# A transformer layer with attention and sparse experts on 8 cores: where routing, casts and late loads stand in the order of work

## The edit

Routing moves from head 13 to the first 26 of the 88 shared gate and up pairs, its steps dealt out between VectorE's products. The table of tokens by slot is no longer scattered through memory: VectorE builds one-hot matrices (lane in a slot chunk; chunk times token number) and 32 matmuls of 78 columns sum them up in one bank. The casts are dealt out anew: 10 instead of 14 ahead of attention, 7 beside each of the first 15 heads as before, 11 instead of none beside the last, 40 instead of 27 beside the shared gate and up products, 10 instead of 30 beside the shared down products. The shared expert's first two loads are issued at head 14 instead of behind attention's loop. In one-chunk blocks four of the next block's transposes and the hidden rows' stand ahead of the wait for the down weights, the rest behind down products. In the last block half of the output weights' transposes stand within a down product. In the last stage the first two token tiles take the output products first and the gathered rows last, loads of the shared rows stand ahead of the stores, and two of the attention loads are issued later. The scalar sigmoids of the routing weights move along.

```diff
+            x = [("x", b + 1, c, g) for c in range(BLOCKS[b + 1][2]) for g in range(4)] if b + 1 < NBLK else []
+            h = [("h", b, g) for g in range(3)] if b >= 0 and BLOCKS[b][2] == 1 else []
+
+            for key in x[:4] + h + x[4:]:
+                self.tp[key] = n
+                n += 1
...
+    stepc = ar(20480, 21760).bitcast(F32).rearrange("p (t c) -> p t c", c=NCHUNK + 1)
+    hotc = ar(21760, 23008).bitcast(F32).rearrange("p (t c) -> p t c", c=NCHUNK)
+    hott = [ar(23008 + i * 1248, 24256 + i * 1248).rearrange("p (t c) -> p t c", c=2 * NCHUNK) for i in range(2)]
+    hotl = [ar(25504, 27552), gstage[:, :]]
+    thrc = ar(27552, 27632).bitcast(F32)
+    iom = ar(27632, 27888).bitcast(F32)
+    tile16, upc, lane = [ar(27888 + i * 32, 27920 + i * 32).bitcast(F32) for i in range(3)]
+    tixf, tixg = ar(28000, 28078).bitcast(F32), ar(28078, 28156).bitcast(F32)
...
-            return t if j < 0 else []
+
+            return t[:4] if j < 0 else t[4:][len(t[4:]) * j // 3:len(t[4:]) * (j + 1) // 3]
...
-        NC0, NCA, NCB = 14, 7, 27
...
+        NC0, NCA, NCE, NCB = 10, 7, 11, 2
...
             if h == 14:
-
-                g.wait_ge(const_pool, 5)
-                g.dma_start(out=tok_d.rearrange("(p k) o -> p (k o)", p=128), in_=tix[:]).then_inc(tok_z, 16)
-                g.wait_ge(tok_z, 16)
-                g.wait_ge(rt_dve, RT_END)
-                for tc in range(TC):
-                    for sl in (slot1, slot2):
-                        g.indirect_dma_start(
-                            out=tok_d, out_offset=bass.IndirectOffsetOnAxis(ap=sl[:, tc:tc + 1], axis=0),
-                            in_=tokid[:, tc:tc + 1], in_offset=None).then_inc(tok_s, 16)
-                g.wait_ge(tok_s, 16 * 2 * TC)
-                with nc.allow_non_contiguous_dma(reason="one table of 23 KB"):
-                    g.dma_start(out=tix[:], in_=tok_d.rearrange("(k p) o -> p (k o)", p=128)).then_inc(tok_ld, 16)
-            if h == 15:
-                break
-            for i in range(NCA):
+                g.wait_ge(pv_done, 12 * NST)
+                load_shared(0)
+                load_shared(1)
+            for i in range(NCE if h == 15 else NCA):
                 cast_part(nx)
                 nx += 1
...
-        g.wait_ge(pv_done, 12 * NST)
-        for hc in range(HSC):
-            if hc >= 2:
-                g.wait_ge(mm, n.mm["su", hc - 2, 3] + 1)
-            g.dma_start(out=sgslot[hc % 2].rearrange("p (dc h) -> p dc h", dc=16),
-                        in_=swg_d[:, hc * 128:(hc + 1) * 128].rearrange("(dc p) h -> p dc h", p=128)
-                        ).then_inc(sg_ld[hc % 2], 16)
-            g.dma_start(out=suslot[hc % 2].rearrange("p (dc h) -> p dc h", dc=16),
-                        in_=swu_d[:, hc * 128:(hc + 1) * 128].rearrange("(dc p) h -> p dc h", p=128)
-                        ).then_inc(su_ld[hc % 2], 16)
+        for hc in range(2, HSC):
+            g.wait_ge(mm, n.mm["su", hc - 2, 3] + 1)
+            load_shared(hc)
             if hc == 12:
                 load_sd(0)
-            n2 = NC0 + NCA * (NH - 1) + (hc + 1) * NCB // HSC
-            while nx < n2:
+            for i in range(NCB):
                 cast_part(nx)
                 nx += 1
         load_sd(1)
...
-        g.wait_ge(tok_ld, 16)
+        g.wait_ge(rt_dve, RT_END)
...
-                g.wait_ge(comb, 3 * (tc - 2) + 2)
+                g.wait_ge(comb, 3 * (tc - 2) + (3 if tc < 4 else 2))
...
+        load_xs(2)
         s.wait_ge(tp_done, LAST_WO + 1)
-        for i in range(2, 5):
-            load_ap(i)
-            if i < 4:
-                load_xs(i)
+        load_ap(2)
+        load_xs(3)
         for tc in range(TC):
+            s.wait_ge(comb, 3 * tc + 3)
+            if tc + 2 < TC:
+                load_sh(tc + 2)
             for q in range(4):
                 bank_read(s, n.mm["o", tc, q])
             s.dma_start(out=out_d[tc * 128:(tc + 1) * 128, :], in_=xsum[tc % 4]).then_inc(out_st[tc % 4], 16)
             if 1 <= tc and tc + 3 < TC:
                 s.wait_ge(out_st[(tc - 1) % 4], 16 * ((tc - 1) // 4 + 1))
                 load_xs(tc + 3)
-            if tc + 2 < TC:
-                s.wait_ge(comb, 3 * tc + 3)
-                load_sh(tc + 2)
+            if tc in (2, 6):
+                load_ap(3 + (tc == 6))
...
-            if h == 13 and s == 4:
-
-                t.wait_ge(rt_dve, RT_MASK)
-                t.matmul(sg_bank("pos")[:, 0:128], tri[:], maskb, start=True, stop=True).then_inc(sg_mm, 1)
-                t.matmul(sg_bank("tot")[:, 0:128], ones_sq[:], maskb, start=True, stop=True).then_inc(sg_mm, 1)
...
+        def group6(i, ops, between=None):
 
             bank_free(t, i)
             last = len(ops) - 1
             for k, (w, x) in enumerate(ops):
+                if between and k == 6:
+                    between()
                 m = t.matmul(bank(i)[:, 0:x.shape[1]], w, x, start=(k == 0), stop=(k == last))
             m.then_inc(mm, 1)
...
+                if (hc, p) == (0, 3):
+
+                    t.wait_ge(rt_dve, RT_MASK)
+                    t.matmul(sg_bank("pos")[:, 0:128], tri[:], maskb, start=True, stop=True).then_inc(sg_mm, 1)
+                    t.matmul(sg_bank("tot")[:, 0:128], ones_sq[:], maskb, start=True, stop=True).then_inc(sg_mm, 1)
+                if (hc, p) == (6, 0):
+
+                    t.wait_ge(rt_dve, RT_HOT)
+                    b = sg_bank("tix")
+                    for i in range(2):
+                        for tc in range(TC):
+                            m = t.matmul(b[:, 0:2 * NCHUNK], hotl[i][:, tc * 128:(tc + 1) * 128], hott[i][:, tc, :],
+                                         start=(i == 0 and tc == 0), stop=(i == 1 and tc == TC - 1))
+                    m.then_inc(sg_mm, 1)
+        for key in ("tot", "tix"):
+            sg_read(t, key)
...
-            t.wait_ge(rd_ld, 16 * (b + 1))
             if nch == 1:
                 for i in moved(b, -1):
...
+            t.wait_ge(rd_ld, 16 * (b + 1))
             for j in range(nch * 4):
                 c, q = divmod(j, 4)
+
+                def wo_half(g0):
+
+                    t.wait_ge(wo_ld[j], 16)
+                    for g4 in (g0, g0 + 1):
+                        group(tp["wo", j, g4], lambda i: won[j][:, (g4 * 4 + i) * 128:(g4 * 4 + i + 1) * 128])
+
                 group6(n.mm["d", b, j], [(hT[:, hc * 512 + c * 128:hc * 512 + (c + 1) * 128],
-                                          RD[:, hc * D + q * 512:hc * D + (q + 1) * 512]) for hc in range(HMC)])
+                                          RD[:, hc * D + q * 512:hc * D + (q + 1) * 512]) for hc in range(HMC)],
+                       (lambda: wo_half(0)) if b == NBLK - 1 else None)
                 for i in moved(b, j):
                     rows(i)
                 if b == NBLK - 1:
-
-                    t.wait_ge(wo_ld[j], 16)
-                    for g4 in range(4):
-                        group(tp["wo", j, g4], lambda i: won[j][:, (g4 * 4 + i) * 128:(g4 * 4 + i + 1) * 128])
+                    wo_half(2)
...
+        def slots_hot(i):
+
+            k, dst = ((k1, slot1), (k2, slot2))[i]
+            rstep(v.tensor_tensor(out=r_a, in0=k, in1=pos, op=ALU.mult))
+            rstep(v.tensor_reduce(out=r_s, in_=r_a, axis=AX.X, op=ALU.add))
+            rstep(v.tensor_copy(out=dst[:], in_=r_s))
+            rstep(v.tensor_tensor(out=stepc, in0=r_s.unsqueeze(2).broadcast_to([128, TC, NCHUNK + 1]),
+                                  in1=thrc.unsqueeze(1).broadcast_to([128, TC, NCHUNK + 1]), op=ALU.is_ge))
+            rstep(v.tensor_tensor(out=hotc, in0=stepc[:, :, 0:NCHUNK], in1=stepc[:, :, 1:NCHUNK + 1], op=ALU.subtract))
+            rstep(v.tensor_reduce(out=upc, in_=stepc, axis=AX.X, op=ALU.add))
+            rstep(v.scalar_tensor_tensor(out=lane, in0=upc, scalar=-128.0, in1=r_s, op0=ALU.mult, op1=ALU.add))
+            rstep(v.tensor_tensor(out=hotl[i].rearrange("p (t l) -> p t l", l=128),
+                                  in0=lane.unsqueeze(2).broadcast_to([128, TC, 128]),
+                                  in1=iom.unsqueeze(1).broadcast_to([128, TC, 128]), op=ALU.is_equal))
+            rstep(v.tensor_scalar(out=hott[i][:, :, 0:NCHUNK], in0=hotc, scalar1=pcol, scalar2=None, op0=ALU.mult))
+            rstep(v.tensor_tensor(out=hott[i][:, :, NCHUNK:2 * NCHUNK], in0=hotc,
+                                  in1=tile16.unsqueeze(2).broadcast_to([128, TC, NCHUNK]), op=ALU.mult))
...
+        def tokens():
+
+            i = n.sg["tix"]
+            v.wait_ge(sg_mm, i + 1)
+            rstep(v.tensor_scalar(out=tixf, in0=PF[2 + i % 2][:, NCHUNK:2 * NCHUNK], scalar1=128.0, scalar2=None,
+                                  op0=ALU.mult))
+            v.tensor_copy(out=tixg, in_=PF[2 + i % 2][:, 0:NCHUNK]).then_inc(sg_ev[i % 2], 1)
+            sg_read(v, "tix")
+            rstep(v.tensor_tensor(out=tixf, in0=tixf, in1=tixg, op=ALU.add))
+            rstep(v.tensor_copy(out=tix[:], in_=tixf))
...
```

(117 more changed lines are left out.)

## What the kernel has to compute

```python
def layer(x):                                        # x: 8 x 2048 tokens x 2048
    xn = layernorm(x)
    return x + attention(xn) + ffn(xn)               # 16 heads of 128, causal, rotary

def ffn(xf):                                         # 8 experts, top 2
    probs = softmax(xf @ gate_w.T)
    weights, indices = top_k(probs, 2)               # then normalized to sum 1
    combine = (weights @ one_hot(indices))           # tokens x 8
    h = silu(xf @ w_gate[e]) * (xf @ w_up[e])        # 2048 -> 1408, for each expert e
    out = sum over e of combine[:, e] * (h @ w_down[e])
    sh = (silu(xf @ shw_gate) * (xf @ shw_up)) @ shw_down    # 2048 -> 2816 -> 2048
    return out + sigmoid(xf @ shgate_w) * sh
```

## The kernel as it stood

| | before |
|---|---|
| time, median of 3 runs | 3804.58 us (3801.8 to 3815.63) |
| profiled execution, its own time | 3806.38 us |
| span of its slowest core (core 7) | 3804.8 us |
| spans of the 8 cores | 3753.0 to 3804.8 us |
| TensorE (PE) busy | 3437.1 us, 90% |
| VectorE (DVE), ScalarE (ACT) busy | 1117.3 us (29%), 887.4 us (23%) |
| HBM traffic over the span | 271 GB/s |

### Profiler output for the unedited kernel

The page is one execution under the profiler, slowest core; times in us unless marked ns, Lnnn a source line. Parts: engine busy times, 40 slices in busy tenths (PEclk is TensorE's granted clock), DMA queues, the critical chain, the costliest instruction groups (busy, mean ns, idle before and its releaser), DMA issues.

```text
span 3804.8 us, 51956 instructions; the slowest of 8 cores (3753.0 to 3804.8 us)
## 1 busy us (share of the span) xinstructions
PE 3437.1 (90%) x18659; PEld 1752.8 (46%) x18659; DVE 1117.3 (29%) x1979; ACT 887.4 (23%) x1482; POOL 437.2 (11%) x535
## 2 busy tenths in 40 slices
PE   4989999999958999999978799989988998899889
PEld 2444444444423444444433344744654475564444
DVE  4346566656645110011000011111111111111376
ACT  4345555555525000000000011110111111111100
POOL 5010111011031110110000000000000000000121
PEclk7999999999979999999999899989998999899999
DMA  9899899798818566955799977993997599995696
GB/s 235 166 118 127 114 124 122 104 122 114 116 16 107 65 71 84 119 78 72 154 138 128 127 226 271 329 343 154 323 337 281 202 334 329 329 345 114 210 286 218
DMA packets 217445, 689.75 MB, mean 181 GB/s; under 512 B 101336, under 2 KB 131048, under 8 KB 203760
## 3 DMA queue, kind: packets, MB, share of 16 engines
q0 software_dynamic: 178208, 573.69, 73.6%
q1 hardware_dynamic: 38992, 112.74, 8.8%
HBM read 829.52 MB, written 200.84 MB: 271 GB/s over the span
## 4 chain that ended last, share of the span: by engine, by line
PE 72%; DMA 17%; another core or an unknown queue 3%; issue 2%; DVE 2%; ACT 2%; SPq 1%; POOL 0%; DVEq 0%; ACTq 0%; POOLq 0%
PE PS_V L1101 16%; PE PS_S L1101 16%; PE PF L1101 16%; PE PF L949 10%; DMA BIG<-gate_s,wix 5%; PE PF L946 4%; DMA down_s<-L_ffn_w_down 4%; PE PS_S L1016 3%; PE PS_V L1035 3%; DMA gate_s<-L_ffn_w_gate 2%; DMA BIG<-down_s,wix 2%; DMA BIG<-L_ffn_shw_down 1%; SPq L870 1%; PE PF L1128 1%
## 5 line engine op out<-in xcount | busy, mean ns | idle before, releaser
L1101 PE MATMUL PS_V<-BIG 128*128 128x512 bf16 (+1 forms) x3926 | 782.0, 358 | 80.0 <-DMA BIG<-L_ffn_shw_down 34.2
L1101 PE MATMUL PF<-BIG 128*128 128x512 bf16 (+1 forms) x3904 | 769.9, 355 | 37.8 <-DMA BIG<-L_ffn_shw_down 21.7
L1101 PE MATMUL PS_S<-BIG 128*128 128x512 bf16 (+1 forms) x3902 | 769.5, 355 | 21.6 <-DMA BIG<-up_s,wix 6.6
L1101 PEld LDWEIGHTS PS_V<-BIG 128*128 128x128 bf16 x3926 | 386.1, 99 | 448.4 <-issue 102.4
L1101 PEld LDWEIGHTS PF<-BIG 128*128 128x128 bf16 x3904 | 383.0, 99 | 397.4 <-issue 49.2
L1101 PEld LDWEIGHTS PS_S<-BIG 128*128 128x128 bf16 x3902 | 382.9, 99 | 381.2 <-issue 38.7
L949 PE MATMUL PF<-BIG 128*128 128x512 bf16 x2048 | 493.9, 386 | 4.6 <-ACT BIG L1635 4.6
L1701 ACT ACTIVATE BIG<-PS_S 128x1024 bf16<-128x1024 f32 (+7 forms) x384 | 297.6, 775 | 438.8 <-PE PS_S L1016 385.0
L1449 DVE TENSOR_TENSOR BIG<-BIG 128x1024 f32<-128x1024 f32 (+7 forms) x352 | 311.4, 885 | 52.7 <-DVE BIG L1441 42.3
L949 PEld LDWEIGHTS PF<-BIG 128*128 128x128 bf16 x2048 | 200.2, 99 | 234.3 <-issue 20.4
L946 PE MATMUL PF<-BIG 128*128 128x512 bf16 x1024 | 245.0, 386 | 3.4 <-issue 3.4
(11 more groups left out here) (261 smaller groups left out, 2065.7 us busy)
## 6 DMA issues: line engine op xcount, KB each, us to landing
gate_s<-L_ffn_w_gate POOLq DMA_DIRECT2D x64, 704.0 KB, 12.9
up_s<-L_ffn_w_up POOLq DMA_DIRECT2D x64, 704.0 KB, 13.6
down_s<-L_ffn_w_down POOLq DMA_DIRECT2D x40, 1024.0 KB, 18.5
BIG<-x SPq DMA_DIRECT2D x32, 1024.0 KB, 15.9
y_s<-BIG SPq DMA_DIRECT2D x39, 512.0 KB, 22.7
out<-BIG SPq DMA_DIRECT2D x16, 1024.0 KB, 5.7
BIG<-L_ffn_shw_gate POOLq DMA_DIRECT2D x22, 512.0 KB, 8.4
BIG<-L_ffn_shw_up POOLq DMA_DIRECT2D x22, 512.0 KB, 10.2
```

Of the source, the lines that this page charges most:

```text
L1101: m = t.matmul(bank(i)[:, 0:x.shape[1]], w, x, start=(k == 0), stop=(k == last))
```

## Forecast, written ahead of the run

The prediction took the kernel to be bound by TensorE nearly everywhere. Its terms, -45 -56 +5 -20 -10 -18, summed to -144, or 3660 us, range 3615 to 3715.

## Timing with the edit

Change in run time: -4.1%.

The changed kernel took 3656.8 us (median of 4 executions) against 3810.11 us of the kernel before on the same chip (also of 4; the table of before has three of them). The ratio is 0.9593, with a 95% interval from 0.9539 to 0.9648, or about 155 us less. Its profiled execution took 3648.88 us, and the span of its slowest core, core 0, is 3647.3 us.

The account below looks back on a forecast made before the run.

Parts of the forecast that it names:

- Casts: Shared down products: 20 of 30 casts go forward, stage returns to TensorE's own time, -56; gate and up perhaps +5.
- The strongest rival: Shared gate and up: casts run as slowly as in the down stage, adding 176 us (3836 us); slower 0.03.
- Routing: End of attention: moving routing steps and replacing scatters by matmuls shrinks 90 us to about 45: -45.
- Experts: One-chunk expert blocks: transposing during the 37.4 us wait for down weights, part returning as gate-weight waits: -20.
- End: Kernel's end: output-weight transposes inside products hide evictions, -10 of 11.7; products no longer wait for gathers, -18 of 19.8.

## Looking back

### Why the prediction held, and where its terms were off

The forecast was 3660 us, within 3615 to 3715; the kernel took 3656.8. The main cause of the gain is the new deal of casts. With the old deal put back alone the kernel took 3709.3 us (a single execution), 45 to 65 us more than the changed kernel (3644 to 3665): the shared down products returned from 305.2 to 361.4 us and attention from 948.6 to 964.4. The second is the end of the scatters. Taken out of the kernel before alone, they gave 44 us (ratio 0.9884, from 0.9832 to 0.9936), of which 24.4 lie in attention; 10.8 lie in the expert blocks and may be due to the regular token table of that run. Put into the changed kernel alone, they cost some 32 us. The third, by comparison of the two traces only, is the end of the kernel, 32 us.

- *Casts.* The forecast said that the shared down products wait for weights while DMA is full of 30 casts, and that with 10 they return to TensorE's own time: -56. They fell by 58.1 us, for the reason given: DMA's share fell from 1.01 to 0.62, the waits for down weights (34.2 and 21.7 us) are gone, and TensorE runs through at its full clock (1.00). It also said that the gate and up products could take 13 more casts, as the old DMA share of 0.61 scaled by their number gives 0.90, perhaps for 5 us. They grew by 1.7 us at a share of 0.83 to 0.89. The strongest rival, that casts there hold up every chunk, came to one late load of 6.8 us on the slowest core.
- *Routing.* The forecast took the 90 us in which VectorE's routing steps and the scatters held up the slowest core, and expected half of them back: -45 in attention. Attention fell by 60.3 us. The step that failed is that all of it was put down to these 90 us, and none to the casts ahead of attention. 14 casts queued before the first key weights, and TensorE waited 12.4 us for these at the start; that wait was in the trace of before and was not priced. With the old deal of casts put back alone, it returned (11.0 to 17.3 us on the 8 cores) and attention was 15.8 us longer. The scatters were worth 24.4 us of attention (taken out of the kernel before) and VectorE's steps 12.6 (put back into the changed kernel), 37.0 together where 45 was forecast. The forecast read from the slowest core that all engines stand still during the scatters; that held on cores 4 to 7, while on cores 0 to 3 TensorE was busy 31 to 39 of some 43 us. The three effects sum to 52.8 of 60.3; the other 7.5 are not assigned, and each effect was measured with other things around it changed. On the kernel's time the steps showed nothing that can be told: with them back it took 3657.8 us.
- *Experts.* The forecast put transposes under the wait for down weights, 37.4 us, and expected part of it to return as waits for gate weights: -20. The blocks became 10.7 us shorter, and with the old order put back alone they took 5.4 us more and the kernel the same time (3659.8 us). This term was mis-sized: the wait for down weights fell from 37.4 to 15.2 us, but the waits for gate weights rose from 13.6 to 55.5, so that the two together rose. DMA moves at a share of 0.89 through the slowest core's blocks in both kernels, and what TensorE saves before one load it waits for the next. Where the rest of the 10.7 us came from stays open.
- *End.* The forecast hid the output weights' transposes within products (-10) and freed the last stage's products from waiting for the gathered rows (-18). The last block's down products and the last stage together fell by 31.7 us (22.9 and 8.8). The wait of the last stage for VectorE fell from 19.8 to 3.7 us, and the transposes' wait for ScalarE, 11.7 us, is gone: 27.8 of the 31.7. No run took this part alone, so its division between transposes and loads is argued from the traces.

That the total came so close is in part luck. In the mean over the cores the stages lost 159 us where 144 were forecast: attention gave 15 us more, for a cause that the forecast did not have, and the experts 9 less.

### What to carry to other kernels

A background copy that is issued ahead of the first load that a stage needs can cost that stage a wait (here 14 casts, and 11 to 17 us); look for it at every place where copies are dealt out, not only where DMA is full. Before hiding work under a wait for a load, see whether the next load is already on its way with time to spare: where DMA was at a share of 0.89 here, TensorE only moved its wait to the next load. A queue that is held for some 45 us by tiny transfers is paid for even when no engine stops, since everything else that it should have issued is late: on the cores where no engine stopped, the stage behind took 16 to 44 us longer.

### What the runs showed of the hardware

While 32 indirect writes of 128 words of 4 bytes ran in the changed kernel, TensorE, VectorE and ScalarE stood nearly still on core 0, where TensorE was busy 6 of 40 us and attention took 34 us longer (33 to 38 on cores 0 to 3); on cores 4 to 7 of the same execution they ran on. In the kernel before it was cores 4 to 7 that stopped (TensorE busy 18 to 24 of some 43 us) and cores 0 to 3 that mostly ran on (31 to 39). Of TensorE's idle time on core 0 between 1040 and 1085 us, the trace gives 18.8 us no cause and puts 18.1 down to ScalarE, which itself waits 36.6 us for something that the trace does not name. The same words written to the same places by plain DMAs, issued at over twice the pace, stopped no core in the execution traced. Why the indirect form stops engines, and why only on one half of the cores, stays open.

In every profile here, of two neighbouring cores (0 and 1, 2 and 3, and so on) the one that enters the expert blocks later takes longer there: in the changed kernel 1231 to 1238 us against 1204 to 1213, in the kernel before 1241 to 1243 against 1220 to 1226. The slowest core, which is the metric, is always one of these late ones. On core 0 DMA moved 302 GB/s over 1080 us of its blocks. The Trainium skill, in "HBM Reference", section "Specifications (TRN2)", says that the two cores of a pair share the bandwidth of one memory domain and gives about 358 GB/s as each core's share. The 302 GB/s lie below that share, and neighbours that slow each other would fit it, but no run left one core of a pair idle, so the cause is not shown.
